# A graph network of four layers: rows by edge slot, and nodes without incoming edges worked on beside the hops

### What is the reference?

```python
def seg(v): return jax.ops.segment_sum(v, dst, num_segments=50000)
# layer 0
rst = x + seg(x[src])
x = _ln(x + relu(rst @ W1 + b1) @ W2 + b2)
# layer 1: 16 hops, edges and self loops, norm = deg^-1/2 of both ends
h = x
for _ in range(16):
    h = 0.9 * segment_sum(norm * h[row], col) + 0.1 * x
x = _ln(x + h)
# layer 2: two convolutions; c1 from x, c2 from c1
msg = x[src] @ W_msg + edge_attr @ W_edge
agg = where(isneginf(segment_max(msg, dst)), 0, segment_max(msg, dst))
c = leaky_relu(agg + x @ W_root + b)
x = _ln(x + c2)
# layer 3: Chebyshev filters of order 2, 3 and 4, three props in all
prop = lambda h: seg(-(dis[src] * dis[dst])[:, None] * h[src])
feats = [_cheb(x, prop, w, b) for w, b in filters]
scale_w = softmax(concat(feats) @ attn_w + attn_b)
h = concat(feats[i] * scale_w[:, i]) @ fus_w + fus_b
h = batchnorm_over_nodes(h) * gamma + beta
x = _ln(x + relu(h))
```

### What does the change do?

The program is written anew. Rows of nodes that have incoming edges live by edge slot from the start (state `x0`, in SBUF); the index of a source's slot is carried as a further column of the gathered rows of the neighbour sum. The neighbour sum is no longer scattered: the rows of the destinations are gathered at the start, and the dense part of layer 0 runs over 98 node tiles and 49 slot tiles, interleaved with histograms and gathers. In hops 2 to 15 the nodes without incoming edges go through all that follows up to the batch norm, one tile per six groups. `old + b` enters a hop through a product with the identity on TensorE, and ScalarE scales the sum. The last group of a pass goes in four quarters. Only the last norm scatters. Loops and barriers are gone; the program is straight line. Cut to its core:

```diff
-            def gather(k, table, w):
-                def f(i, j, ch=None):
-                    pl.wait_ge(staged, k * GROUPS + cnt(i, j) + 1)
-                    for q in range(Q):
-                        pl.indirect_dma_start(G[:, j, q * w:q * w + w], None, table,
-                                              bass.IndirectOffsetOnAxis(ap=get_st[:, j, q:q + 1], axis=0)).then_inc(got[j], 16)
-            scatter_pass(SUM0, t["x"], C, agg_tab, C, out_rows)
+            def gather_to(out, table, idx, g, q, s):
+                col = g * Q + q
+                pl.indirect_dma_start(out, None, table, bass.IndirectOffsetOnAxis(ap=idx[:, col:col + 1], axis=0)).then_inc(S[s], 16)
+            for g in range(GROUPS):
+                for q in range(Q):
+                    gather_to(xs(g)[:, q * C:(q + 1) * C], t["x"], dst_i, g, q, gx[g % R])
+            def gather_group(k, g, table, idx, w=C):
+                m = turn_no(k, g)
+                if m >= R:
+                    pl.wait_ge(S["taken"], quarters(m - R))
+                for q in range(Q):
+                    gather_to(G[:, g % R, q * w:q * w + w], table, idx, g, q, gq[q] if g == LAST else got[g % R])
+            gather_pass(SUM0, aug, src_i, AW)
+            for k in range(HOP1 + 1, HOPL + 1):
+                pl.wait_ge(S["wrote"], wrote_after(k - 1))
+                gather_pass(k, hop_tab, hop_i[(k - 1) % 2])
...
-            scatter_pass(CHEB3, q_tab[1], C, f_tab, FX, cheb_f)
+            gather_pass(CHEB3, q_tab[1], q_i)
+            landed(pl, z_st, TILES)
+            for m, (kind, g) in enumerate(final):
+                if kind == "slot":
+                    pl.wait_ge(S["z_out"], at("z_out", m + 1))
                     for q in range(Q):
+                        col = g * Q + q
+                        pl.indirect_dma_start(t["out"], bass.IndirectOffsetOnAxis(ap=put_i[:, col:col + 1], axis=0),
+                                              z_s[g % R][:, q * C:(q + 1) * C], None, bounds_check=NP - 1, oob_is_err=False).then_inc(S[put[g % R]], 16)
...
+            def old_part(k, g, qs=tuple(range(Q))):
+                MM(pout_of(m, qs)[:, at_], ident[:, :], pre[(m - GROUPS) % 3][:, at_], start=True, stop=False, skip_group_check=True)
+            for k in range(HOP1, HOPL):
+                for s in range(GROUPS):
+                    for qs in subs(s):
+                        old_part(k, s, qs)
+                        turn(k, s, qs)
+                        if s < LAST:
+                            if k >= 2:
+                                pe_own(k, s)
+                        back(k, s, qs)
...
-                    V.tensor_tensor(a, pout[S3[j]][:, 0:QC], old[:, b], ALU.add).then_inc(freed, 1)
-                    ch.step(V.tensor_tensor(v3(a), v3(a), spread(w_hop[:, at(i, j, Q)]), ALU.mult))
-                        V.scalar_tensor_tensor(state[:, b], g0[:, b], ALPHA, a, ALU.mult, ALU.add).then_inc(done, 1)
+            def ahead(k, g):
+                TT(pre[m % 3], state(g), b_ld[m % 5], ALU.add).then_inc(S["pred"], 1)
+            def scale(k, g, qs):
+                for q in qs:
+                    ins = A(state_q(g, q), pout_of(m, qs)[:, q * C:(q + 1) * C], ACT.Copy, scale=w_hop[:, col:col + 1])
...
+            def z_squares(m):
+                for q in range(Q):
+                    ins = A(spare[:, q * C:(q + 1) * C], bank[m % 2][:, q * C:(q + 1) * C], ACT.Square, accum_out=s_[:, q:q + 1])
+                ch.step(ins)
+                A(s_[:, Q:2 * Q], s_[:, 0:Q], ACT.Sqrt, bias=eps_c[:, :], scale=1.0 / C).then_inc(S["z_sq"], 1)
+            for m in range(len(final) + 1):
+                if m < len(final):
+                    z_relu(m)
+                if m >= 1:
+                    z_squares(m - 1)
```

More of the change, by code:

```diff
@@ L53, with turn_no, quarters, ring_uses @@
 IDX = GROUPS * Q
+BINS = TILES + GROUPS
+SUM0, HOP1, HOPL = 0, 1, HOPS
+MAX1, MAX2, CHEB1, CHEB2, CHEB3 = HOPS + 1, HOPS + 2, HOPS + 3, HOPS + 4, HOPS + 5
+def turn_no(k, g):
+    return k * GROUPS + g
+def quarters(m, q=Q - 1):
+    return Q * m + q + 1
+def ring_uses(k, g):
+    per = [len([x for x in range(LAST) if x % R == j]) for j in range(R)]
+    return k * per[g % R] + g // R + 1
+def subs(g, split=True):
+    return [(q,) for q in range(Q)] if g == LAST and split else [tuple(range(Q))]
+def cols(g, q):
+    return slice(q * P, (q + 1) * P) if g == LAST else slice(q, GRP, Q)
+def before(m, g, qs=tuple(range(Q))):
+    if len(qs) == Q:
+        return quarters(m - (1 if g == 0 else 2))
+    return quarters(m, qs[0] - 2) if qs[0] >= 2 else quarters(m - 2 + qs[0])
+def v3(ap, w=C):
+    return ap.rearrange("p (q c) -> p q c", c=w)
+def spread(ap, w=C):
+    return ap.unsqueeze(2).to_broadcast([P, Q, w])
+def node_rows(tab, n):
+    return tab[n * GRP:(n + 1) * GRP, :].rearrange("(p q) c -> p q c", p=P)
+def slot_rows(tab, base, g, c0=0, c1=None):
+    part = tab[base + g * GRP:base + (g + 1) * GRP, c0:c1 or tab.shape[1]]
+    return part.rearrange("(q p) c -> p q c" if g == LAST else "(p q) c -> p q c", p=P)
+def slot_part(tab, base, g, q):
+    at = base + g * GRP + q * P
+    return tab[at:at + P, :]
+class Chain:
+    def __init__(self, eng, s):
+        self.eng, self.s, self.n = eng, s, 0
+    def step(self, ins):
+        ins.then_inc(self.s, 1)
+        self.n += 1
+        self.eng.wait_ge(self.s, self.n)
 def build(nc, t):
@@ L124, in build @@
[L124 to L157, removed]
@@ L228, in build @@
[L228 to L272, removed]
@@ new lines, in goes_on, with all_go_on, at @@
+        def goes_on(name, old, left):
+            S[name], base[name] = S[old], base.get(old, 0) + left
+            return name
+        def all_go_on(name, old, left):
+            return [goes_on(f"{name}{j}", o, left(j)) for j, o in enumerate(old)]
+        def at(name, v):
+            return base.get(name, 0) + v
+        N1, N2 = 35, 35
+        front = [("node", n) for n in range(N1 + N2)]
+        n = N1 + N2
+        for g in range(GROUPS):
+            front.append(("slot", g))
+            while n < TILES and n - N1 - N2 < (g + 1) * (TILES - N1 - N2) / 41:
+                front.append(("node", n))
+                n += 1
@@ new lines, in build, with part, item, copied @@
+        item_of = {it: m for m, it in enumerate(front)}
+        ITEMS = len(front)
+        def part(total, steps, i):
+            return range(total * i // steps, total * (i + 1) // steps)
+        def item(m, kind=None):
+            if 0 <= m < ITEMS and kind in (None, front[m][0]):
+                return front[m][1]
+            return None
+        def copied(m):
+            kind, i = front[m]
+            return ("xcop_n", i + 1) if kind == "node" else ("zed", i + 1)
+        CHUNKS = [range(c, min(c + AUG_T, TILES)) for c in range(0, TILES, AUG_T)]
@@ new lines, in aug_loads, with own, landed, slot_free @@
+        def aug_loads(c):
+            return 16 * sum(len(CHUNKS[x]) for x in range(c % 3, c + 1, 3))
+        def own(k, s, lag):
+            now = (k - 2) * GROUPS + s - lag
+            return now // 6 if now % 6 == 0 and 0 <= now // 6 < TILES else None
+        def landed(eng, sems, n, each=16):
+            for j, s in enumerate(sems):
+                eng.wait_ge(S[s], at(s, each * len(range(j, n, len(sems)))))
+        def slot_free(eng, sems, i, each=16):
+            if each * (i // len(sems)) > 0:
+                eng.wait_ge(S[sems[i % len(sems)]], at(sems[i % len(sems)], each * (i // len(sems))))
@@ L405, in _, with z_loaded, f_loaded @@
+        z_st = all_go_on("z_st", u_st, uses(2 * GROUPS, 4))
+        block = ctx.enter_context(nc.Block())
+        final = [("node", i) for i in range(TILES)] + [("slot", i) for i in range(GROUPS)]
+        def z_loaded(m):
+            return sum(32 if final[x][0] == "node" else 16 for x in range(m % 4, m + 1, 4))
+        def f_loaded(n, g):
+            m = n * GROUPS + g
+            return sum(32 if x < GROUPS else 64 for x in range(m % 3, m + 1, 3))
         @block.sync
         def _(sp):
-            for s_ in st:
-                sp.sem_inc(s_, CREDIT)
@@ new lines, in nd_load @@
+            def nd_load(i):
+                if i < 3:
+                    sp.wait_ge(S["scanned"], quarters(turn_no(MAX2, LAST)))
+                if i - 2 > 0:
+                    sp.wait_ge(S["u_made"], at("u_made", i - 2))
+                g = i % GROUPS
+                D(nd_l[i % 3][0:C, :], diss_d[g * GRP:(g + 1) * GRP].partition_broadcast(C)).then_inc(S[nld[i % 3]], 16)
+            for i in range(3):
+                nd_load(i)
+            for s in range(GROUPS):
+                q_store(0, s)
+                nd_load(s + 3)
+                u_store(0, s)
@@ new lines, in f_store @@
+            def f_store(g):
+                sp.wait_ge(S["f_out"], at("f_out", g + 1))
+                D(slot_rows(f23_d, 0, g), v3(f_l[g % 3], 2 * C)).then_inc(S[f_st[g % 3]], 16)
+            for g in range(3):
+                x_loads(0, g)
```

(295 more changed lines are left out.)

2440 lines of the change are left out of this document (1307 added, 1133 removed).

### What does the profiler show before the change?

One profiled execution on the slowest core, in us unless ns is written; L12 is line 12 of the kernel. 1 busy time (PEld: TensorE's weight loads), 2 busy tenths in 40 slices (PEclk: granted clock), 3 DMA queues, 4 the chain that ended last, 5 costly groups with the idle time before them and its releaser, 6 DMA issues. The chain is left out here.

```text
span 8027.0 us, 95196 instructions
## 1 busy us (share of the span) xinstructions
PE 3841.2 (48%) x17892; PEld 3064.7 (38%) x17892; DVE 5119.4 (64%) x9501; ACT 1414.4 (18%) x5544; POOL 5385.6 (67%) x5597
## 2 busy tenths in 40 slices
PE   3436702344444444444444444435885336787710
PEld 1224501234333433343334333324774225665500
DVE  4447914666666666666666666686596433337999
ACT  0005710000000000000000000022221001115745
POOL 5774577777777777777777777775665766654455
PEclk8667855555555555555555555556896556779955
DMA  4116723444434443344344344423453595447845
GB/s 139 48 41 202 262 60 84 111 112 110 109 108 111 115 110 106 110 115 110 108 110 114 108 110 110 111 68 90 121 144 106 106 99 102 119 119 222 250 152 158
DMA packets 793529, 961.45 MB, mean 120 GB/s; under 512 B 323494, under 2 KB 690671, under 8 KB 791608
## 3 DMA queue, kind: packets, MB, share of 16 engines
q1 hardware_dynamic: 628312, 684.40, 26.1%
q0 software_dynamic: 163072, 256.52, 17.7%
q10 hardware_dynamic: 2016, 19.27, 0.6%
HBM read 471.27 MB, written 503.06 MB: 121 GB/s over the span
## 5 line engine op out<-in xcount | busy, mean ns | idle before, releaser
L585 POOL DMA_INDIRECT G<-hop_tab,get_st x2940 | 2869.7, 976 | 1080.5 <-issue 917.2
L701 PE MATMUL ps<-ident,G 128*96 128x128 f32 x4312 | 1101.1, 407 | 2812.6 <-DMA G<-hop_tab,get_st 1681.9
L1198 DVE TENSOR_TENSOR_SCAN sc<-keep,sc,ps 96x512 f32<-96x512 f32 (+1 forms) x980 | 1248.6, 1274 | 1457.0 <-PE ps L701 1443.7
L701 PEld LDWEIGHTS ps<-ident,G 128*96 128x96 f32 x4312 | 694.0, 185 | 3072.8 <-issue 2188.8
L714 PE MATMUL ps<-ident,sc 96*128 96x96 f32 x3920 | 828.8, 364 | 291.4 <-DVE sc L1198 287.3
L714 PEld LDWEIGHTS ps<-ident,sc 96*128 96x128 f32 x3920 | 709.6, 226 | 395.3 <-DVE sc L1198 327.0
L585 POOL DMA_INDIRECT G<-x_tab,get_st x392 | 382.4, 976 | 205.7 <-issue 116.4
L1331 DVE TENSOR_TENSOR tmp<-tmp,w_hop 128x384 f32<-128x384 f32 x784 | 439.8, 561 | 107.4 <-DVE tmp L1329 27.8
L585 POOL DMA_INDIRECT G<-q_tab,get_st x392 | 375.7, 959 | 181.7 <-issue 124.1
L1333 DVE SCALAR_TENSOR_TENSOR big<-big,tmp 128x384 f32 (+1 forms) x735 | 412.3, 561 | 94.4 <-DVE tmp L1331 3.8
L585 POOL DMA_INDIRECT G<-aug,get_st x392 | 375.0, 957 | 123.6 <-issue 118.8
(11 more groups left out here) (225 smaller groups left out, 8399.1 us busy)
## 6 DMA issues: line engine op xcount, KB each, us to landing
hop_tab<-big SPq DMA_DIRECT2D x882, 192.0 KB, 1.9
big<-f_tab SPq DMA_DIRECT2D x98, 774.0 KB, 4.8
f_tab<-zero_row SPq DMA_DIRECT2D x98, 582.0 KB, 4.3
G<-hop_tab,get_st POOLq DMA_INDIRECT x2940
x_tab<-out_r SPq DMA_DIRECT2D x196, 192.0 KB, 1.9
c_tab<-out_r SPq DMA_DIRECT2D x147, 192.0 KB, 2.6
big<-x_tab SPq DMA_DIRECT2D x147, 192.0 KB, 2.8
aug<-big SPq DMA_DIRECT2D x98, 200.0 KB, 2.0
```

Source lines behind the costliest of these rows:

```text
L585: pl.indirect_dma_start(G[:, j, q * w:q * w + w], None, table, bass.IndirectOffsetOnAxis(ap=get_st[:, j, q:q + 1], axis=0)).then_inc(got[j ...
L701: last = nc.tensor.transpose(banks[S[j]][0:C, q::Q], G[:, j, q * w:q * w + C], ident[:, :])
L1198: V.tensor_tensor_scan(sc[0:C, S3[j], :], m, src, sc[0:C, S3[j - 1], GRP - 1:GRP], *ops).then_inc(scanned, 1)
```

### What were the times without the change?

| | |
|---|---|
| median of 3 runs | 8045.57 us (8032.25 to 8075.06) |
| profiled execution | 8028.96 us, span 8027.0 us |
| mean granted TensorE clock | 0.603 |
| instructions | 95196 |
| busy: PE, DVE, ACT, POOL | 3841.2, 5119.4, 1414.4, 5385.6 us |
| 0 to 580 us: neighbour sum, with scatter | 580 us |
| 580 to 1025: dense pass of layer 0 | 445 us |
| 1025 to 1537: rows of destinations, first hop | 512 us |
| 1537 to 5472: hops 2 to 16 | 3935 us |
| 5512 to 6070: two maxima | 558 us |
| 6070 to 7190: three Chebyshev props, the last with scatter | 1120 us |
| 7190 to 7650: attention | 460 us |
| 7650 to 8027: last norm | 377 us |

### What was predicted before the run?

GpSimd's indirect DMAs were taken to set the pace. Front 640, first hop 260, fifteen hops 3870, two max passes 540, three Chebyshev passes 800 and end 590 summed to 6700 us, range 6450 to 7050.

### What happened to the run time?

Slower: a run takes 28.8% more time than it did.

The new program takes 10355.38 us (median of 4 runs, 10349.66 to 10369.32), the old one 8038.91 us (4 runs): 1.288 times as long, interval 1.2835 to 1.2919. The forecast was 6700 us, so it failed by direction and by 3655 us. The profiled execution has a span of 10367.6 us.

A forecast was written before the change was run, and what follows sets the result against it.

The forecast's parts named there:

- GpSimd's gathers set the pace, and the other engines wait for rows: In the hop passes GpSimd's indirect DMAs, 0.976 us plus some 0.31 us of issue each, bound the time; 258 us per hop.
- The attention goes into the hops, where there is room: The attention pass (460 us) moves into the hops, where VectorE was busy 2654 of 3935 us, so it fits.
- The other side: In all 23 passes a group takes 6.4 us instead of 5.1, adding 1465 us: 8165 us; chance of slower 0.04.
- Each instruction loaded for one use: Whole program: without loops each instruction is loaded for a single use, part of the slower case; no separate size, chance 0.04.
- Front 640 us: Before the first hop: 147 tiles at about 4 us, partly beside two gather passes, 640 us.
- First hop 260 us: The first of the hop passes, counted apart from the other fifteen, was put at 260 us.
- Max passes 540: The two max passes together were put at 540 us.
- Chebyshev passes 800: The three Chebyshev passes together were put at 800 us.
- End 590 us: Last pass: 98 tiles at about 3.3 us (squares with accumulator reads, root, relu), then 196 scatters at 1.3 us; 590 us.
- The price of a gather: In the gather passes each gather keeps its cost of 0.976 us, with some 0.31 us of issue before the next.

### Why was the prediction wrong?

The main cause of the slowdown is TensorE's float32 products. The change turned transposes into products that add in PSUM, added a product for the old part of a hop (`old + b`), and moved more products of the nodes without incoming edges (the nodes' work) beside the hops. A float32 product is issued twice where a float32 transpose is issued once, and TensorE's busy time went from 3841 to 8448 us. With every product of rows and weights reading bfloat16, so that it is issued once (in one pass, below), and nothing else changed but the rounding of the results, the kernel took 7682.6 us instead of 10355.38 (the old kernel, with float32 products of its own: 8038.91).

- *GpSimd's gathers set the pace, and the other engines wait for rows.* True of the old kernel's hops, and carried over to the new one without a sum of TensorE's work. In hops 2 to 16 TensorE has 6.1 us of work per group of 512 edge slots (4477 us in 735 groups), the group's four gathers take 5.1 us, and a hop took 342 us where 258 was forecast. Per pass GpSimd waited 44 us for TensorE to free buffers (661.9 / 15), and 50 us at its end, where the forecast had under 10. This is the step that failed.
- *The attention goes into the hops, where there is room.* The room was read on VectorE, and it was there (2240 us busy of 5131). The room that counted was TensorE's. With only the products of the nodes' work in one pass a hop took 289 us, with only the hops' own 278, with all 268.
- *The other side was named* (the group becomes the pace: a further product per group, at the low clock) but priced at 6.4 us per group and 8165 us, and given a chance of 0.04. In the hops the mechanism was that one, with 342 us / 49 = 7.0 us per group, the end of the pass included. What made it so dear, two issues per product, could have been read from the old trace: 98 tiles of four products with weights show 784 instructions, 0.48 us per product (187.6 / 392), and a transpose of as many columns a single instruction of 0.21 us (616.3 / 2916). The clock did not make it dearer than priced: it was 0.66 in these hops, where 0.51 was assumed, and the run with all products in one pass had only 0.53.
- *Each instruction loaded for one use.* That rival had no part that shows: the first Chebyshev prop, in the same straight-line program, took 260 us, and with all products in one pass the hops of that program took 268.
- *Front 640 us* (all that comes before the first hop). The first hop began at 1464 us. Of the 824 us above the forecast, 386 went with products in one pass (1078 us then). In the kernel after GpSimd waits 422 us for the table of the neighbour sum, and VectorE, in order, spends 275 of 260 to 676 us waiting for loads of the edge flags (two buffer groups, 185.3 + 90.2 us). That these loads are the cause is read from the trace and wasn't tried.
- *First hop 260 us.* It took 509, and 412 with the hops' products in one pass. The histogram of out-degrees beside it, 237 us of TensorE by its two lines, was left out of the sum; what the pass would take without it wasn't tried.
- *Max passes 540, Chebyshev passes 800.* They took 987 and 1708 us, and 653 and 1065 with products in one pass. Within the third prop a serial loop of products, VectorE's steps and a reload into a ring of three cost 250 us of that stage; turning the order of three VectorE steps took the kernel to 10143.86 us.
- *End 590 us.* It took 569, and the 98 node tiles 3.2 us each (9799.0 to 10110.9) where 3.3 were forecast, but by luck: the forecast had ScalarE set that pace, and it was TensorE, by the profile busy 316.00 of the 316 us from 9799. With all products in one pass the same tiles took 2.0 us each (196.9 us, ScalarE busy 191.1) and the end 454 us. The price of a gather was right: 0.99 us in hops 2 to 16 (2901.55 / 2940), and 0.31 of issue.

Of the 3668 us by which the profiled execution missed the forecast (10367.6 - 6700), 2687 went when all products were issued once (10367.6 - 7680.9). The other 981 lie in all stages but the last, which then ended 136 us below its forecast, and their causes stay open. The loop in the third prop is a part of them (TensorE still waits 280.2 us for the reload in that run), but turning the order was only tried with float32 products.

### What carries over to other kernels?

When work moves to where an engine idles, add up the new work per group on every engine, and compare it with the pace; the room of one engine says nothing of another's. Count instructions per product in the old trace before replacing a float32 transpose by a product that adds. And in a software pipeline a ring of buffers as deep as the lag between loading and freeing makes a serial loop: the third prop's ring of three cost 15.8 us per group, and 10.0 once its buffers were freed earlier.

### What did the runs show of the hardware?

In hops 2 to 16 a float32 product of 96 columns cost 0.52 us of TensorE (two instructions of 0.26, 1436.7 / 5488) at a mean granted clock of 0.66, the same in bfloat16 0.14 us (375.5 / 2744) at 0.53; with 384 columns (56 of 777 products had 96) it was 1.30 (1008.0 / 777) against 0.46 us (356.7 / 777). The Trainium skill, in "FP8 and Floating Point Precision", section "TensorE Precision Notes", says that true float32 takes four passes through the array; the trace agrees with its direction, at ratios of 3.8 and 2.8 of busy time, though the float32 side had the higher clock, and shows each float32 product as two instructions and not four. In the old kernel's hops, at 0.51, a float32 transpose of 96 columns took 0.21 us (616.3 / 2916) and a float32 product of 96 columns 0.48 us (187.6 / 392).

TensorE stayed at a mean granted clock of 0.66 over 5131 us in which it was busy 87% of the time, between its levels of 1.2 and 2.4 GHz; in the hops with all products, or only the hops' own, in one pass it had 0.53 and 0.54, with only the nodes' products in one pass 0.71 (busy 82%). A busy engine alone didn't bring the upper level: in the 98 node tiles of the last norm, all float32 products, TensorE was by the profile busy 316.00 of 316 us, at a mean of 0.50, the lower level.
